# Second layer of a routed block: rows of its second expert by products with one-hot matrices, transposes of each next expert's rows behind the up product

## The chip, the cores and the metric

The kernel runs on all 8 cores of one Trainium2 chip. Each core owns 256 of the 2048 token rows: four cores share a sequence of 1024 tokens, compute the first layer for the whole sequence each for itself, and the attention and the second layer for their own 256 rows. The cores exchange nothing. The metric is the time on the device of the slowest core, in microseconds (us).

## The reference

Three residual steps on `x` of shape (2, 1024, 512) in fp32, each on a layer norm without weights:

```python
x = x + 0.5 * ffn(layernorm(x))
x = x + attention(layernorm(x))          # 16 heads of 32, q/k/v and output projections of 512
x = x + 0.5 * ffn(layernorm(x))          # the same weights as the first ffn

def ffn(h):                              # h: (tokens, 512), 8 experts, inner width 352
    probs = softmax(h @ router_w.T)
    vals, idx = top_k(probs, 2)          # normalised to sum 1
    out = 0
    for e in range(8):
        gate, up = split(h @ gate_up_proj[e].T)
        out += combine[:, e] * ((silu(gate) * up) @ down_proj[e].T)
    return out
```

## The kernel before

The program has five hand-written instruction streams, one per engine, ordered by semaphores; each engine runs its stream in the written order. A routed layer `m` (0 or 1) works on blocks of up to 128 rows of one expert. In the second layer (`m = 1`, this case) there is one block per expert, `blocks.plain[1][0]` to `[7]`; a sweep for overflowing experts follows, which these inputs don't enter.

**Routing and lists.** TensorE's `dispatch(1)` transposes the two tiles of normalised rows, forms the router's logits and a prefix sum, from which VectorE's `route(1)` gives each token its place in the block of each expert (`place`). `mark_rows` (L1377) marks places as one-hot rows per expert, TensorE's `table` (L1923) multiplies them with token numbers, and `list_rows` (L1385 to L1388) turns that into `token_row`, the list by which GpSimd's `gather` (L813) fetches the rows of a block from `h_rows` in device memory into one of three slots of `rows`.

**The first block.** Its rows come without a gather (`rows_slot` is None): VectorE compares the places of expert 0 with 0 to 127 (`in_first`, L1333), and `front_by_products` (L1945) multiplies the two tiles of normalised rows, still on chip, with that one-hot matrix: 4 column chunks x 2 tiles. The result is the transposed block in a bank of PSUM. For other blocks `front` on TensorE (L1935) waits for the gather and makes 4 transposes into the same bank. In both cases ScalarE's `front` (L994) copies the bank to `rowsT_hi`, and VectorE's `front` (L1449) writes the remainder `rowsT_lo`; products are made as hi x hi, hi x lo and lo x hi.

**A round.** `run_blocks` calls `start(i, before)` and `finish(i, before)` for i = 0 to 8 on every engine; `before` is block i-1. The order in a round, per engine, where `front(i+1)` stands where the helper `front_in` puts it:

- TensorE: [`front` of block i+1 if i > 0], `gate(i)` (12 products, waits for `rows_lo` of block i and for the split weights), `back_acts` of block i-1 (3 transposes, L2044), `up(i)` (12 products), [`front` of block 1 if i = 0], `table` of expert i+4, `back_y` of block i-1 (down projection, L2057).
- ScalarE: [`front`], first two chunks of `split_gu` (L940) for expert i+1, silu of `gate(i)` (L1002), `back_acts` copy (L1023), [`front` if i = 0], last two chunks of `split_gu`, copy of the result (L1034).
- VectorE: [`front`], first two chunks of `split_gu` (L1248, the low halves of the weights, each waits for ScalarE's chunk), `mark_rows`, last two chunks, `product(i)` (L1458, silu times up), [`front` if i = 0], `list_rows`.
- GpSimd: `gather` of block i+3, `scatter` (L823) of the result of block i-1; ahead of the rounds `begin` gathers blocks 1 and 2.
- SyncE: loads of the weights of later experts, as their buffers come free.

`split_gu` runs in rounds 1 to 6 only. The function that places `front`, before:

```python
def front_in(i, late):
    return blocks.plain[1][i + 1:i + 2] if late == (i == 0) else []
```

Of the kernel before, what the change touches and what calls it, by code (L numbers as in the profile page):

```python
# [28 lines left out]
ALU = mybir.AluOpType  # L29
# [7 lines left out]
P = 128  # L37
# [11 lines left out]
class Blocks:  # L49
# [8 lines left out]
    def __init__(self, experts, tiles):  # L58
        self.plain, self.sweep = [], []
        self.slot, self.bank, self.rows_slot = {}, {}, {}  # L60
        for m, kb in enumerate(tiles):
            plain = [(m, e, k) for e in range(experts) for k in ((2, 0, 1) if m == 0 else (0,))]
            sweep = [(m, e, k) for e in range(experts) for k in range(2 if m == 0 else 1, kb)]
            for i, b in enumerate(plain):
                self.slot[b], self.bank[b], self.rows_slot[b] = i % 2 if m else b[2], i % 2, i % 3
            if m:

                self.rows_slot[plain[0]] = None
            self.plain.append(plain)
            self.sweep.append(sweep)  # L70
        order = sum(self.plain, [])
        whole = [b for b in order if not self.short(b)]

        self.n = {b: n + 1 for n, b in enumerate(order)}
        self.rows_free = self.before(order, self.rows_slot)
        self.slot_free = self.before(order, self.slot)
        self.bank_free = self.before(order, self.bank)

        self.kept = self.plain[-1][-2:]
        self.own = {b for b in order if b[0:2] == (0, experts - 1)}  # L80
        self.uses, self.rows_uses = self.count(whole, self.slot, self.own), self.count(order, self.rows_slot)
        self.firsts = len(self.plain[0])
# [31 lines left out]
def macaron_block(nc, x, w_gu, w_dn, w_router, w_attn, b_out, consts, key_blocks, h_rows, y_rows, out):  # L114
# [3 lines left out]
    QT = QUERIES // P  # L118
# [135 lines left out]
    with ExitStack() as ctx:  # L254
        def sb(where, name, shape, dt=F32):
            return where.enter_context(nc.sbuf_tensor(name, shape, dt))
# [36 lines left out]
        with ExitStack() as moe:  # L293
# [26 lines left out]
            h_more = sb(moe, "h_more", [P, TT - 4, D])  # L320

            gu_raw += [h_more[:].rearrange("p t d -> p (t d)"), x_sb[:, QT:TT, :].rearrange("p t d -> p (t d)")[:, 0:GU_COLS]]
            in_first, *is_kept = (h_more[:, n, 0:QT * P].rearrange("p (t r) -> p t r", r=P) for n in range(1 + KEPT))
            logits = sb(moe, "logits", [P, TT, NE])
            top = sb(moe, "top", [P, TT, 1])
            shifted = sb(moe, "shifted", [P, TT, NE])
# [30 lines left out]
            kept_in_tile = sb(moe, "kept_in_tile", [P, KEPT, QT])  # L357
            not_used = sb(moe, "not_used", [P, 1])
            not_far = sb(moe, "not_far", [P, 1])
            first_place = sb(moe, "first_place", [P, QT, 1])  # L360
            token_row = sb(moe, "token_row", [P, NE, KBMAX], U32)
            result_row = sb(moe, "result_row", [P, NE, KBMAX], U32)
            beyond_row = sb(moe, "beyond_row", [P, NE], U32)
# [196 lines left out]
            return engine.value_load(counts[0:1, e:e + 1], min_val=0, max_val=TOK)  # L560

        def front_in(i, late):
            return blocks.plain[1][i + 1:i + 2] if late == (i == 0) else []

        def wait_rows_in(engine, b):
            engine.wait_ge(rows_in[blocks.rows_slot[b]], 16 * blocks.rows_uses[b])
# [663 lines left out]
        def _(dve):  # L1230
# [63 lines left out]
            def route(m):  # L1294
# [30 lines left out]
                link(v.scalar_tensor_tensor(out=place[:, ts, :], in0=missed[:, ts, :], scalar=FAR,  # L1325
                                            in1=bank[:, 0:T * NE].rearrange("p (t e) -> p t e", e=NE), op0=ALU.mult, op1=ALU.add))
                if m:
                    v.tensor_copy(first_place[:], place[:, ts, 0:1])
                v.tensor_scalar(block_bits[:, ts, :], place[:, ts, :], P.bit_length() - 1, None, ALU.logical_shift_right)
                link(v.tensor_scalar(row_bits[:, ts, :], place[:, ts, :], P - 1, None, ALU.bitwise_and))  # L1330
                if m:

                    v.tensor_tensor(in_first, first_place[:].to_broadcast([P, QT, P]), iota.unsqueeze(1).to_broadcast([P, QT, P]),  # L1333
                                    ALU.is_equal).then_inc(first_marked, 1)
                v.tensor_copy(in_row[:, ts, :], row_bits[:, ts, :])
                link(v.tensor_copy(block_of[:, ts, :], block_bits[:, ts, :]))
# [6 lines left out]
                                     counts_f[:].unsqueeze(2).to_broadcast([P, NE, KB]), ALU.is_ge))  # L1343
                if m:
                    front(blocks.plain[m][0])
                list_rows(m, 0)
                if m == 0:
                    place_rows(m, slice(1, NE))
# [97 lines left out]
            def front(b):  # L1446
                many = SHORT if blocks.short(b) else P
                dve.wait_ge(rows_hi, blocks.n[b])
                v.tensor_tensor(rowsT(rowsT_lo, b), rows_bank(b)[:, 0:KC * many].rearrange("p (c t) -> p c t", t=many),  # L1449
                                rowsT(rowsT_hi, b).bitcast(F32), ALU.subtract).then_inc(rows_lo, 1)  # L1450
# [382 lines left out]
        def _(pe):  # L1833
# [102 lines left out]
                                      ident[0:many, 0:many])  # L1936
                mm.then_inc(rows_full, 1)

            def front_by_products(b):

                pe.wait_ge(first_marked, 1)
                pe.wait_ge(rows_lo, blocks.n[b] - 1)
                for c in range(KC):
                    for t in range(QT):
                        mm = pe.matmul(ps[:, ROWS_BANK, c * P:(c + 1) * P], h_tile(1, t)[:, c * P:(c + 1) * P], in_first[:, t, :],  # L1945
                                       start=t == 0, stop=t == QT - 1)
                mm.then_inc(rows_full, 1)

# [143 lines left out]
            def start(i, before):  # L2092
                plain = blocks.plain[1]
                for b in front_in(i, False):
                    front(b)
                if i < len(plain):
                    gate(plain[i])
                if i == 0:
                    for e in range(LISTS_BEFORE, FIRST_LISTS[1]):
                        table(1, e)  # L2100
                if before:
                    back_acts(before)
                if i < len(plain):
                    up(plain[i])
                for b in front_in(i, True):
                    front(b)
                for e in table_at(1, i):
                    table(1, e)

# [263 lines left out]
```

## Time and profile before

| | before |
|---|---|
| time, median of 3 runs | 460.02 us (459.14 to 460.8) |
| profiled execution, its own time | 462.03 us |
| its span, slowest core (core 5) | 460.2 us |
| spans of all cores | 449.5 to 460.2 us |
| TensorE busy, slowest core | 410.9 us (89%) |
| VectorE busy | 312.6 us (68%) |
| ScalarE busy | 213.8 us (46%) |
| GpSimd busy | 110.8 us (24%) |

The span runs from the first to the last instruction of a core. In the rows below PE is TensorE's products, PEld its weight loads, DVE VectorE, ACT ScalarE, POOL GpSimd, SP SyncE; L1839 is line 1839 of the kernel. Matmul ends are modelled, so times of single matmuls overlap. The second layer's rounds lie between 384 and 451 us on core 5.

### The profile page before, as it was taken

What the parts mean: (1) busy time and instruction counts of PE and PEld (TensorE: products, weight loads), DVE (VectorE), ACT (ScalarE), POOL (GpSimd) and SP (SyncE); (2) the same over time, 40 slices, a digit from 0 to 9 for tenths busy, and PEclk for the clock granted to TensorE, in tenths of its full rate; (3) what the DMA queues carried; (4) which work ended last, traced back from release to release, by engine and by line L of the source; (5) the groups of instructions that cost most, each with busy time, mean ns of one, the idle gap of its engine ahead of it and who ended that gap; (6) DMA issues with size and microseconds to landing.
All of it is one profiled execution on the core that took longest, in us unless ns stands there. A gap on an engine that the chain in (4) does not pass through costs nothing.

```text
span 460.2 us, 7991 instructions; the slowest of 8 cores (449.5 to 460.2 us)
## 1 busy us (share of the span) xinstructions
PE 410.9 (89%) x2931; PEld 320.7 (70%) x2931; DVE 312.6 (68%) x726; ACT 213.8 (46%) x350; POOL 110.8 (24%) x124
## 2 busy tenths in 40 slices
PE   3887999999999889999898799998988977799995
PEld 3576988988998778587676566665554666677862
DVE  3976557755753737999745377698998764567545
ACT  1734355655553636324421735437566143365730
POOL 0005043344336220000001024152345302033100
PEclk9897999999999989999999899999989999799999
DMA  7983345765765542536613722133860787489222
GB/s 211 339 219 100 131 140 208 255 188 174 240 216 175 206 147 95 180 117 155 115 47 99 173 62 62 44 70 80 255 194 1 204 264 204 49 259 281 88 65 96
DMA packets 23157, 71.43 MB, mean 155 GB/s; under 512 B 4879, under 2 KB 7439, under 8 KB 20546
## 3 DMA queue, kind: packets, MB, share of 16 engines
q1 hardware_dynamic: 18898, 59.11, 43.4%
q0 software_dynamic: 4208, 11.67, 9.3%
q8 instruction: 28, 0.46, 0.4%
q14 instruction: 23, 0.19, 0.2%
HBM read 53.91 MB, written 9.44 MB: 138 GB/s over the span
## 4 chain that ended last, share of the span: by engine, by line
PE 60%; DVE 16%; DMA 9%; issue 5%; SPq 5%; ACT 3%; POOL 1%; DVEq 0%; POOLq 0%; ACTq 0%
PE ps L1839 27%; PE ps L2004 8%; DMA rows<-h_rows,token_row 5%; PE ps L2214 4%; SPq L600 4%; PE ps L2057 3%; PE ps L2186 3%; PE ps L1935 3%; DVE block_max L1688 3%; DMA x_sb<-x 2%; PE ps L2226 2%; DVE gu_lo L1248 2%; DMA pair<-y_rows 1%; PE ps L2291 1%; PE ps L2194 1%
## 5 line engine op out<-in xcount | busy, mean ns | idle before, releaser
L1248 DVE TENSOR_TENSOR gu_lo<-gu_raw,gu_hi 128x704 fp32r<-128x704 f32 (+1 forms) x67 | 55.2, 854 | 27.8 <-ACT gu_hi L940 19.6
L813 POOL DMA_INDIRECT rows<-h_rows,token_row x31 | 35.7, 1152 | 102.0 <-DVE result_row L1388 93.6
L1688 DVE TENSOR_REDUCE block_max<-ps 128x4 f32<-128x512 f32 x64 | 42.2, 686 | 19.4 <-PE ps L2186 18.8
L940 ACT ACTIVATE gu_hi<-gu_raw 128x704 fp32r<-128x704 f32 (+1 forms) x68 | 49.7, 756 | 11.7 <-PE ps L2291 9.3
L1210 ACT ACTIVATE pair<-ps 128x1024 f32<-128x1024 f32 x32 | 32.6, 1022 | 22.9 <-PE ps L2226 22.8
L921 POOL TENSOR_TENSOR x_sb<-x_sb,block_weight 128x256 f32<-128x256 f32 x27 | 20.3, 750 | 76.6 <-DVE block_weight L1731 76.1
L1839 PE MATMUL ps<-rowsT_hi,gu_hi 128*128 128x288 f32 (+1 forms) x192 | 35.5, 308 | 2.2 <-issue 2.2
L823 POOL DMA_INDIRECT y_rows<-y_sb,result_row x20 | 21.2, 1059 | 65.7 <-ACT y_sb L1034 62.3
L1034 ACT ACTIVATE y_sb<-ps 128x512 f32<-128x512 f32 (+1 forms) x29 | 15.0, 521 | 44.7 <-PE ps L2057 22.9
L2004 PE MATMUL ps<-dn_hi,actsT 128*128 128x512 f32 (+3 forms) x102 | 35.8, 408 | 0.0
L1856 PE MATMUL ps<-const 128*128 128x128 f32 x194 | 28.4, 307 | 7.2 <-DVE counts L1648 7.2
L1839 PE MATMUL ps<-rowsT_lo,gu_hi 128*128 128x288 f32 (+1 forms) x192 | 34.5, 302 | 0.4 <-issue 0.4
L2186 PE MATMUL ps<-kst,qst 96*128 96x512 f32 x64 | 28.1, 464 | 6.9 <-DVE block_max L1688 3.6
L1839 PE MATMUL ps<-rowsT_hi,gu_lo 128*128 128x288 f32 (+1 forms) x192 | 33.8, 298 | 0.1
L1856 PEld LDWEIGHTS ps<-const 128*128 128x128 f32 x194 | 26.8, 219 | 7.5 <-DVE counts L1648 7.2
L1449 DVE TENSOR_TENSOR rowsT_lo<-ps,rowsT_hi 128x512 fp32r<-128x512 f32 (+1 forms) x32 | 18.8, 587 | 18.6 <-ACT rowsT_hi L994 18.3
L1839 PEld LDWEIGHTS ps<-rowsT_hi,gu_hi 128*128 128x128 f32 (+1 forms) x192 | 28.4, 185 | 3.5 <-issue 2.6
L1839 PEld LDWEIGHTS ps<-rowsT_lo,gu_hi 128*128 128x128 f32 (+1 forms) x192 | 28.6, 186 | 0.6 <-issue 0.6
L1839 PEld LDWEIGHTS ps<-rowsT_hi,gu_lo 128*128 128x128 f32 (+1 forms) x192 | 28.4, 184 | 0.2 <-issue 0.2
L2186 PEld LDWEIGHTS ps<-kst,qst 96*128 96x128 f32 x64 | 11.8, 188 | 20.7 <-DVE block_max L1688 13.9
L1935 PE MATMUL ps<-const,rows 128*128 128x128 f32 (+1 forms) x124 | 18.6, 274 | 8.5 <-DMA rows<-h_rows,token_row 7.7
L1467 DVE TENSOR_TENSOR acts<-silu,ps 128x288 f32<-128x288 f32 (+1 forms) x24 | 10.9, 453 | 21.4 <-PE ps L1839 12.9
(208 smaller groups left out, 879.0 us busy)
## 6 DMA issues: line engine op xcount, KB each, us to landing
gu_raw<-w_gu SPq DMA_DIRECT2D x14, 1408.0 KB
dn_raw<-w_dn SPq DMA_DIRECT2D x12, 768.0 KB
pair<-y_rows SPq DMA_DIRECT2D x10, 512.0 KB, 5.2
kst<-kT_hi SPq DMA_DIRECT2D x62, 64.0 KB, 2.0
gu_raw<-w_attn SPq DMA_DIRECT2D x3, 1024.0 KB
dn_more<-w_dn SPq DMA_DIRECT2D x4, 768.0 KB, 11.2
x_sb<-w_gu SPq DMA_DIRECT2D x2, 1408.0 KB, 9.1
x_sb<-x SPq DMA_DIRECT2D x4, 512.0 KB, 7.8
```

What stands on the lines that cost most here:

```text
L813: nc.gpsimd.indirect_dma_start(out=rows[0:rows_of_block, slot, :], out_offset=None, in_=h_rows, in_offset=bass.IndirectOffsetOnAxis(ap=tok ...
L823: nc.gpsimd.indirect_dma_start(out=y_rows, out_offset=bass.IndirectOffsetOnAxis(ap=result_row[:, e, k:k + 1], axis=0), in_=y_sb[:, slot, : ...
L921: nc.gpsimd.tensor_tensor(weight_total[:, g % 2, :], weight_total[:, g % 2, :], block_weight[:, step % 2, :], ALU.add).then_inc(totals_add ...
L940: nc.scalar.activation(gu_hi[:, j % 2, cols], gu_raw[place][:, cols], ACT.Copy).then_inc(gu_hi_done, 1)
L1210: nc.scalar.activation(probsT[:, step % 2, :, :].rearrange("p h q -> p (h q)"), ps[:, banks, :].rearrange("p b q -> p (b q)"), ACT.Exp, sc ...
L1248: v.tensor_tensor(gu_lo[:, j % 2, cols], gu_raw[raw_place(j)[0]][:, cols], gu_hi[:, j % 2, cols].bitcast(F32), ALU.subtract).then_inc(gu_l ...
L1688: v.tensor_reduce(block_max[:, q, half * HALF_BLOCKS:(half + 1) * HALF_BLOCKS, h], bank.rearrange("p (j k) -> p j k", k=P), AX.X, ALU.max) ...
L1839: mm = pe.matmul(to, lhs(c, a), rhs(c, b), start=n == 0, stop=n == len(parts) - 1)
L1856: pe.matmul(ps[:, bank, 0:P], ident, ident, start=True, stop=True)
L1935: mm = pe.transpose(rows_bank(b)[:, c * many:(c + 1) * many], rows[0:many, slot, c * P:(c + 1) * P], ident[0:many, 0:many])
L2004: mm = pe.matmul(ps[0:SHORT if k == 2 else P, Y_BANKS[k], :], wide_acts(actsT_lo if a else actsT_hi, c)[:, PLACE[k]], (dn_lo if b else dn_ ...
L2186: mm = pe.matmul(bank, qst[0:STACK, g * HG + h, q * P:(q + 1) * P], kst[0:STACK, g % 2, h, half * BANK:(half + 1) * BANK], start=True, sto ...
```

## The change

Block 1 of the second layer (expert 1) now also gets its rows by products: it has no slot in `rows` and so no gather, VectorE writes a second one-hot matrix `in_second` behind the first block's `front`, and TensorE's `front_by_products` takes the matrix and the count of marks to wait for. It stands where the transposes of block 1 stood, behind `up(0)`. And `front_in` gives the late place in every round: on TensorE the transposes of block i+1 stand behind `up(i)`, on ScalarE the copy behind the copy of the activations of block i-1, on VectorE the low half behind `product(i)`.

```diff
-                self.rows_slot[plain[0]] = None
+                self.rows_slot[plain[0]] = self.rows_slot[plain[1]] = None
...
-            in_first, *is_kept = (h_more[:, n, 0:QT * P].rearrange("p (t r) -> p t r", r=P) for n in range(1 + KEPT))
+            in_first, in_second, *is_kept = (h_more[:, n, 0:QT * P].rearrange("p (t r) -> p t r", r=P) for n in range(2 + KEPT))
...
         def front_in(i, late):
-            return blocks.plain[1][i + 1:i + 2] if late == (i == 0) else []
+            return blocks.plain[1][i + 1:i + 2] if late else []
...
                 if m:
-                    v.tensor_copy(first_place[:], place[:, ts, 0:1])
+                    v.tensor_copy(first_place[:], place[:, ts, 0:2])
...
-                    v.tensor_tensor(in_first, first_place[:].to_broadcast([P, QT, P]), iota.unsqueeze(1).to_broadcast([P, QT, P]),
+                    v.tensor_tensor(in_first, first_place[:, :, 0:1].to_broadcast([P, QT, P]), iota.unsqueeze(1).to_broadcast([P, QT, P]),
                                     ALU.is_equal).then_inc(first_marked, 1)
...
                 if m:
                     front(blocks.plain[m][0])
+                    v.tensor_tensor(in_second, first_place[:, :, 1:2].to_broadcast([P, QT, P]), iota.unsqueeze(1).to_broadcast([P, QT, P]),
+                                    ALU.is_equal).then_inc(first_marked, 1)
                 list_rows(m, 0)
...
-            def front_by_products(b):
+            def front_by_products(b, marks=in_first, marked=1):
 
-                pe.wait_ge(first_marked, 1)
+                pe.wait_ge(first_marked, marked)
                 pe.wait_ge(rows_lo, blocks.n[b] - 1)
                 for c in range(KC):
                     for t in range(QT):
-                        mm = pe.matmul(ps[:, ROWS_BANK, c * P:(c + 1) * P], h_tile(1, t)[:, c * P:(c + 1) * P], in_first[:, t, :],
+                        mm = pe.matmul(ps[:, ROWS_BANK, c * P:(c + 1) * P], h_tile(1, t)[:, c * P:(c + 1) * P], marks[:, t, :],
                                        start=t == 0, stop=t == QT - 1)
...
                 for b in front_in(i, True):
-                    front(b)
+                    if i:
+                        front(b)
+                    else:
+                        front_by_products(b, in_second, 2)
```

## Rows read from the trace of the kernel before

**Rows 1.** Spans of cores: core, its span, its mean granted clock

```profile
core 4: 459.8 us, clock 0.981
core 5: 460.2 us, clock 0.970
```

**Rows 2.** Chain that ended last, core 5, second layer: start us, us, what

```profile
387.27 7.09 DMA rows<-h_rows,token_row
...
395.51 3.34 PE ps L1839 x12
...
399.19 1.93 PE ps L1839 x12
...
414.01 12.20 DMA rows<-h_rows,token_row
```

**Rows 3.** Timeline of TensorE, core 5: start us, us, instruction, idle before

```profile
379.35 2.02 PE L1945 MATMUL ps<-h_more,h_sb 128*128 128x128 f32 x16 [0.49 <-issue]
...
386.50 0.88 PE L1839 MATMUL ps<-gu_hi,rowsT_hi 128*128 128x352 f32 x4
...
404.09 0.88 PE L1839 MATMUL ps<-gu_hi,rowsT_hi 128*128 128x352 f32 x4
...
406.32 0.89 PE L1839 MATMUL ps<-gu_hi,rowsT_hi 128*128 128x352 f32 x4
...
408.33 0.25 PE L1923 MATMUL ps<-token,at_row 128*128 128x2 bf16 x4
...
411.10 0.60 PE L1935 MATMUL ps<-const,rows 128*128 128x128 f32 x4
411.46 0.88 PE L1839 MATMUL ps<-gu_hi,rowsT_hi 128*128 128x352 f32 x4
...
442.89 0.89 PE L1839 MATMUL ps<-gu_hi,rowsT_hi 128*128 128x352 f32 x4
```

**Rows 4.** Timeline of ScalarE, core 5

```profile
381.41 0.60 ACT L994 ACTIVATE rowsT_hi<-ps 128x512 fp32r<-128x512 f32 x1 [7.64 <-PE ps L1945]
...
404.43 0.59 ACT L994 ACTIVATE rowsT_hi<-ps 128x512 fp32r<-128x512 f32 x1
404.90 1.48 ACT L940 ACTIVATE gu_hi<-x_sb 128x704 fp32r<-128x704 f32 x2
```

**Rows 5.** Timeline of VectorE, core 5

```profile
382.12 0.69 DVE L1449 TENSOR_TENSOR rowsT_lo<-ps,rowsT_hi 128x512 fp32r<-128x512 f32 x1 [1.09 <-ACT rowsT_hi L994]
...
383.05 0.75 DVE L1377 TENSOR_TENSOR at_row<-in_row,const 128x256 bf16<-128x256 f32 x2
...
405.73 1.69 DVE L1248 TENSOR_TENSOR gu_lo<-x_sb,gu_hi 128x704 fp32r<-128x704 f32 x2
...
407.89 1.70 DVE L1248 TENSOR_TENSOR gu_lo<-x_sb,gu_hi 128x704 fp32r<-128x704 f32 x2
409.50 0.52 DVE L1458 TENSOR_TENSOR acts<-silu,ps 128x352 f32<-128x352 f32 x1
409.94 0.15 DVE L1385 TENSOR_SCALAR is_second<-ps 128x2 f32<-128x2 f32 x1
```

**Rows 6.** Timeline of core 0, VectorE and the TensorE instruction it releases

```profile
391.97 0.69 DVE L1449 TENSOR_TENSOR rowsT_lo<-ps,rowsT_hi 128x512 fp32r<-128x512 f32 x1 [1.87 <-ACT rowsT_hi L994]
...
392.81 0.94 PE L1935 MATMUL ps<-const,rows 128*128 128x128 f32 x4 [1.43 <-DVE rowsT_lo L1449]
```

**Rows 7.** Timeline of TensorE, core 4

```profile
379.43 2.02 PE L1945 MATMUL ps<-h_more,h_sb 128*128 128x128 f32 x16 [0.50 <-issue]
...
441.60 0.89 PE L1839 MATMUL ps<-gu_hi,rowsT_hi 128*128 128x352 f32 x4
```

**Rows 8.** Stretches, cores 5, 5, 4: length, PE busy, granted clock, DMA

```profile
226.30:232.00 5.70, 3.56 (x15) 1.00 0.40 101
333.70:341.00 7.30, 5.26 (x41) 0.77 0.94 266
...
450.20:456.00 5.80, 3.73 (x9) 1.00 0.02 4
```

More of the change, by code:

```diff
@@ L359, in macaron_block @@
             not_far = sb(moe, "not_far", [P, 1])
-            first_place = sb(moe, "first_place", [P, QT, 1])
+            first_place = sb(moe, "first_place", [P, QT, 2])
             token_row = sb(moe, "token_row", [P, NE, KBMAX], U32)
```

## The prediction, made before the changed kernel was run

> **What bounds the kernel now.** I read the cores' spans first, then the chain that ended last in order of time, then the timelines of TensorE, ScalarE and VectorE in the second layer. The profiled execution took 462.03 us; its slowest core spans 460.2 us, so 1.8 us lie around the span, and the median of the runs shown is 460.02 us. I make the sum as a difference on the profiled spans and add it to the median. Core 5 (460.2) and core 4 (459.8) end last and almost together [rows 1], so what happens to both matters.
>
> In the second layer the chain is almost all TensorE, with one large exception at the head: 7.09 us of a gather into `rows` from `h_rows` [rows 2]. That is the gather of block 2. Block 1's gather stands ahead of it on GpSimd's queue, TensorE sits in front of the transposes of both, and the wait leaves the engine at its lower clock: the twelve products of gate 1 take 3.34 us, those of up 1 only 1.93 us [rows 2]. After that a round repeats with TensorE never idle: gate at 404.09, three transposes of activations, up at 406.32, table at 408.33, down projection, the next block's transposes at 411.10, next gate at 411.46 [rows 3]. A round is 411.46 - 404.09 = 7.37 us. So two questions decide: how much of the head goes, and whether the new place of the transposes still feeds the next gate in time.
>
> **Part 1, the head.** Removed: one gather on GpSimd and its 256 KB, four transposes of block 1, and the wait of TensorE's queue for that gather (gate 1, the activations and up 1 are queued behind it). Added: sixteen products of the kind that make block 0's rows, 2.02 us [rows 3], and a second marking on VectorE. The marking has 256 elements per partition like the marks of the expert tables, of which two in a row take 0.75 us, so I cost it at 0.37 us [rows 5]; it stands ahead of the list and marks for which TensorE's second table waits, with gate 0 queued behind that, so I count all of it on the path. The copy of two columns in place of one costs nothing that a row shows.
>
> From the start of block 0's products (S = 379.35 on core 5) to up 0 is 386.50 - 379.35 = 7.15 us [rows 3], with the marking 7.52. An up product holds the queue for 408.33 - 406.32 = 2.01 us [rows 3], so block 1's products start at S + 9.53 and end at S + 11.55. From there I follow block 0's own rows: ScalarE starts its copy 0.04 us after the products (379.35 + 2.02 = 381.37, then 381.41) [rows 3, 4], VectorE starts the low half 0.71 us after that and takes 0.69 us [rows 4, 5]. From the end of such a low half to TensorE's next instruction is 392.81 - (391.97 + 0.69) = 0.15 us on core 0 [rows 6]. Gate 1 starts at S + 11.55 + 0.04 + 0.71 + 0.69 + 0.15 = S + 13.1, that is at 392.45 on core 5. Before, its products stand at 395.51 and at the lower clock [rows 2]. What is late next is this copy and subtraction, no longer a transfer. Block 2's rows are now wanted behind up 1, 4.24 us into that round (below), at 396.7; they landed at 387.27 + 7.09 = 394.4 even with block 1's gather ahead [rows 2].
>
> **Part 2, the moved transposes.** Six rounds (i = 1 to 6) change. On TensorE the four transposes of block i+1 go from ahead of gate i to behind up i: nothing added or removed, but the next gate now follows after one table and one down projection. Between up's end at 408.33 and the next transposes at 411.10 that cover is 2.77 us [rows 3]. What has to fit is the copy on ScalarE and the low half on VectorE.
>
> Both are issued from queues that keep program order, and I read what now stands around them. On ScalarE the copy moves behind silu and the activations' copy, ahead of the **second pair** of the next expert's weight chunks (`split_gu`, chunks 2 and 3). On VectorE the low half moves behind `product(i)`, and in front of `product(i)` stands the subtraction for that same second pair, which waits for ScalarE's pair. So ScalarE's pair waits for TensorE's transposes, VectorE's pair for ScalarE's, and the rows' low half is behind all of it. Step by step, from gate's start: gate and the activations' transposes 406.32 - 404.09 = 2.23, up 2.01, so the transposes start at 4.24 [rows 3]. They take 0.60 us [rows 3], and ScalarE starts at 4.86 with a hand-over of 0.02. Copy to the weight pair: 404.90 - 404.43 = 0.47. Pair to VectorE's pair: 405.73 - 404.90 = 0.83. VectorE's pair to `product`: 409.50 - 407.89 = 1.61. `product` to the next: 409.94 - 409.50 = 0.44. The low half 0.69 [rows 4, 5]. To the gate 0.15 [rows 6]. Sum: 4.24 + 0.62 + 0.47 + 0.83 + 1.61 + 0.44 + 0.69 + 0.15 = 9.05 us; with the hand-over uncertain by 0.1 either way I use 9.04. Against 7.37 this is a new wait of 1.67 us ahead of each of gates 2 to 7, a little longer in rounds without a table, since the table is part of the cover. `product(i)` is late too, but what waits for it (the activations' transposes of round i+1) is queued behind gate i+1 anyway.
>
> Later transfers don't become the bound. SyncE's weight loads wait for VectorE's second pair, which ends 7.85 us into the round in place of 5.5, and a load is wanted three rounds later. The slowest one in the chain runs 12.20 us from its start at 414.01 [rows 2]; the gathers hang on the down projections as before, and block 6's would start near 411.6 and land near 424, wanted at 392.45 + 4 x 9.04 + 4.24 = 432.9.
>
> **Sum.** Up 7 starts 2.23 us after gate 7. Core 5: 379.35 + 13.1 + 6 x 9.04 + 2.23 = 448.9 against 442.89 [rows 3]: +6.0. Core 4: 379.43 + 13.1 + 54.24 + 2.23 = 449.0 against 441.60 [rows 7]: +7.4. Behind up 7 nothing changes. The ends are 460.2 + 6.0 = 466.2 and 459.8 + 7.4 = 467.2 [rows 1]; the slowest core is 7.0 us later.
>
> **TensorE's clock** is an open cost. A wait can take the engine from 2.4 to 1.2 GHz, and one such stretch costs 3.34 - 1.93 = 1.4 us [rows 2]. Below nothing it can't be, since the rounds of before are at full clock. From above it is 6 x 1.4 = 8.4 us. Nearest rows: a stretch with 7.30 - 5.26 = 2.04 us without products lost the clock (0.77 granted), one with 2.14 us kept it (1.00), one on core 4 with 2.07 us too [rows 8], so near 2.1 us either can happen. My waits are shorter, 1.7 us and a little more, so I take the low end; but two cores at the top have six such waits each, and I take half of one loss, 0.7 us. Forecast: 460.02 + 7.0 + 0.7 = **467.7 us**.
>
> The Trainium skill ("TensorE: Matmul & The Clock Gate", section "HAM oscillation — how this bites in real kernels") describes a loop whose every round waits and starts cold again, so that the step is paid each round and not once. By it the rounds here could cost up to the 8.4 us above; rows 8 speak against every round, and it is a rival.
>
> **Rivals.**
> *The clock falls in two rounds or more.* For it: waits that recur every 9 us, and a drop after 2.04 us [rows 8]. Against: the waits are shorter than that one. Two losses give 467.0 + 2.8 = 469.8, three 471.2, all six 475.4.
> *The cover holds, and only the head's gain is left (faster).* Without the weight pair between, copy, low half and hand-over are 0.62 + 0.71 + 0.69 + 0.15 = 2.2 us from the transposes, under the cover of 2.77 us; the point from which it decides is rows ready 7.37 us into the round. Then up 7 on core 4 is at 379.43 + 13.1 + 6 x 7.37 + 2.23 = 439.0 against 441.60, 2.6 us sooner, and its span 457.2; core 5 would end at 456.2. The slowest core is 3.0 us sooner: 457.0 us. Against it stands the order of the two queues, which the timelines show: VectorE's second pair at 407.89 stands ahead of `product` at 409.50 [rows 5].
> *The wait is there but under half as long* (0.6 us a round, one chunk's worth of the pair hidden): 6 x 0.6 less the head's 3 us, within 460 to 462.
> *The change doesn't do what it says:* block 2's gather takes the place of block 1's as a wait. It would have to land after 396.7, 2.3 us later than it did behind another gather; then the head's gain is lost and the end is near 470.
>
> **How the numbers follow.** Forecast with none or one clock loss 0.61; two losses or more 0.22; cover holds 0.07; half wait 0.05; late gather 0.05. A measurement of this kernel can tell about 0.3%, 1.4 us, from no change. Slower: 0.61 + 0.22 + 0.05 and half of the half-wait case, 0.90; same 0.03; faster 0.07. The range: a low end of 465.0 (wait 1.3 us in place of 1.67, no clock loss) and a high end of 471.5 (three losses); it leaves out the faster case, the half wait and four losses or more.
>
> **What would show it.** Gate 1 some 13 us behind block 0's products, with no wait for a DMA ahead of it; rounds of 9 us; a wait of TensorE ahead of each of gates 2 to 7 ended by `rowsT_lo` of VectorE; VectorE's second weight pair ended by ScalarE and starting after the transposes. Rounds near 7.4 us would make the prediction wrong at part 2, a first gate at 395 at part 1, and a granted clock under 1.00 in several rounds would show the first rival.

## The result, and the profile after

| | before | after |
|---|---|---|
| time, median of 5 runs each | 460.60 us | 473.00 us |
| ratio, 95% interval | | 1.0237 (1.0198 to 1.0277) |
| profiled execution, its own time | 462.03 us | 473.0 us |
| span of the slowest core | 460.2 us (core 5) | 471.1 us (core 6) |
| spans of all cores | 449.5 to 460.2 us | 460.5 to 471.1 us |

The change makes the kernel 2.4% slower. The direction was forecast, the size was not: 473.0 us stands above the 467.7 us of the forecast and above the range's end of 471.5. One of the five executions of the changed kernel, at 498.62 us, fell in a slow state in which six cores had a mean granted clock of 0.91 or less; the ratios and all means over executions leave such executions out, and the median of the other four is 472.04 us.

In the changed kernel the wide products of gate and up have the line L1841, products with a one-hot matrix L1947, transposes L1937, the low half of the rows L1451, `product` L1460. The page of after (slowest core, core 6), its part 1 and one group of its part 5:

```profile
PE 418.6 (89%) x2943; PEld 327.0 (69%) x2943; DVE 312.1 (66%) x727; ACT 213.7 (45%) x350; POOL 109.7 (23%) x123
...
L1841 PE MATMUL ps<-gu_hi,rowsT_hi 128*128 128x352 f32 x64 | 15.0, 357 | 10.6 <-DVE rowsT_lo L1451 10.1
```

The busy times of VectorE, ScalarE and GpSimd are those of before within 1.1 us; TensorE's is 7.7 us more, on a core with a mean granted clock of 0.960 against 0.970 on core 5 of before. What is new is the last number: ahead of the first products of gates and ups TensorE was idle for 10.6 us, 10.1 of them until the rows' low half was written.

TensorE on core 5 of after, which answers to [rows 3] (start us, us, instruction, idle before):

```profile
377.48 2.02 PE L1947 MATMUL ps<-h_more,h_sb 128*128 128x128 f32 x16 [0.49 <-issue]
...
381.99 0.25 PE L1925 MATMUL ps<-token,at_row 128*128 128x2 bf16 x4 [1.18 <-DVE at_row L1379]
382.78 1.51 PE L1841 MATMUL ps<-gu_hi,rowsT_hi 128*128 128x352 f32 x4 [0.54 <-issue]
...
386.54 0.88 PE L1841 MATMUL ps<-gu_hi,rowsT_hi 128*128 128x352 f32 x4
...
388.54 1.95 PE L1947 MATMUL ps<-h_more,h_sb 128*128 128x128 f32 x16
...
391.90 0.90 PE L1841 MATMUL ps<-gu_hi,rowsT_hi 128*128 128x352 f32 x4 [1.33 <-DVE rowsT_lo L1451]
...
400.90 0.91 PE L1841 MATMUL ps<-gu_hi,rowsT_hi 128*128 128x352 f32 x4 [1.36 <-DVE rowsT_lo L1451]
...
403.16 0.89 PE L1841 MATMUL ps<-gu_hi,rowsT_hi 128*128 128x352 f32 x4
...
405.18 0.60 PE L1937 MATMUL ps<-const,rows 128*128 128x128 f32 x4
...
405.72 2.82 PE L2059 MATMUL ps<-dn_raw,acts 128*128 128x512 f32 x6
409.90 0.43 PE L1841 MATMUL ps<-gu_hi,rowsT_hi 128*128 128x352 f32 x1 [1.36 <-DVE rowsT_lo L1451]
```

The head first. There is no wait for a DMA any more: block 1's products follow up 0 at 388.54 and gate 1 stands at 391.90, 14.42 us behind block 0's products. A round is 409.90 - 400.90 = 9.00 us in place of 7.37, with a wait of 1.36 us in it. Who is late shows on the two other engines, ScalarE (first fence, answers to [rows 4]) and VectorE (second fence, [rows 5]) of the same core and round:

```profile
405.82 0.60 ACT L994 ACTIVATE rowsT_hi<-ps 128x512 fp32r<-128x512 f32 x1 [1.79 <-PE ps L1937]
406.31 1.46 ACT L940 ACTIVATE gu_hi<-x_sb 128x704 fp32r<-128x704 f32 x2
```

```profile
407.12 1.69 DVE L1248 TENSOR_TENSOR gu_lo<-x_sb,gu_hi 128x704 fp32r<-128x704 f32 x2 [4.02 <-ACT gu_hi L940]
408.74 0.52 DVE L1460 TENSOR_TENSOR acts<-silu,ps 128x352 f32<-128x352 f32 x1
409.17 0.68 DVE L1451 TENSOR_TENSOR rowsT_lo<-ps,rowsT_hi 128x512 fp32r<-128x512 f32 x1
```

ScalarE sat 1.79 us until the transposes were done and only then began the second pair of weight chunks; VectorE sat 4.02 us for that pair, and the rows' low half stands behind it. The copy that the low half needs had been there since 406.42.

Stretches of core 5 of after (length, then busy time of TensorE, its weight loads, VectorE, ScalarE, GpSimd, each with its count; then granted clock, DMA share and GB/s):

```profile
382.78:386.54 3.76, 3.76 (x20) 3.62 (x21) 0.25 (x1) 0.00 (x0) 0.00 (x0) 0.55 0.02 4
...
400.90:409.90 9.00, 7.64 (x41) 5.80 (x41) 4.95 (x11) 4.75 (x9) 2.35 (x2) 1.00 0.79 283
...
427.90:436.90 9.00, 7.45 (x37) 5.62 (x37) 4.33 (x7) 4.76 (x9) 1.73 (x2) 1.00 0.04 14
```

The second row is a round with a table, the third one without: 9.00 us both, since the chain over ScalarE and VectorE sets the end, and the idle part grows from 1.36 to 1.55 us. The granted clock is 1.00 in both. The first row is gate 0 with its tables: it lies at 0.55, near the 1.2 GHz level, and takes 3.76 us.

To compare kernels without the part ahead of the second layer, I take for each core the stretch from the first of block 0's products (S) to the first of the products that put the last block's results into token order (L2305, after: L2310); behind those 7.6 us remain on nearly every core. Mean over the eight cores, with gate 1's place behind S, and the earliest and latest S of the cores:

| kernel, profiled execution | S to last products | gate 1 behind S | S |
|---|---|---|---|
| before (the one predicted from) | 71.0 (core 4: 72.8, core 5: 73.3) | 12.6 to 15.8, mean 14.2 | 374.1 to 379.9 |
| before, second execution | 71.0 | 12.3 to 15.9, mean 13.9 | 372.4 to 383.1 |
| after | 79.9 | 14.4 on six cores, 12.9 on two | 373.8 to 383.5 |
| after, second execution | 79.9 | 14.4 on five cores, 12.8 to 13.1 on three | 372.6 to 383.0 |

The change adds 8.9 us to this stretch on the mean core.

### The profile page after: what moved, and what is told of

It reads as the page before. It is cut to its first block and busy times, and to the rows that moved or that the text cites. A ratio compares the mean times of both kernels' runs of the same rounds, so it can differ in the third digit from the quotient of the medians.

```text
span 471.1 us, 8014 instructions; the slowest of 8 cores (460.5 to 471.1 us)
## 1 busy us (share of the span) xinstructions
PE 418.6 (89%) x2943; PEld 327.0 (69%) x2943; DVE 312.1 (66%) x727; ACT 213.7 (45%) x350; POOL 109.7 (23%) x123
## 5 line engine op out<-in xcount | busy, mean ns | idle before, releaser
L813 POOL DMA_INDIRECT rows<-h_rows,token_row x30 | 34.2, 1140 | 106.4 <-DVE result_row L1390 97.7
L823 POOL DMA_INDIRECT y_rows<-y_sb,result_row x20 | 22.2, 1112 | 71.0 <-ACT y_sb L1034 68.6
L1841 PE MATMUL ps<-rowsT_hi,gu_hi 128*128 128x288 f32 (+1 forms) x192 | 36.3, 313 | 2.6 <-issue 2.6
L1858 PE MATMUL ps<-const 128*128 128x128 f32 x194 | 31.8, 331 | 6.9 <-DVE counts L1650 6.9
L1858 PEld LDWEIGHTS ps<-const 128*128 128x128 f32 x194 | 30.1, 242 | 7.2 <-DVE counts L1650 6.9
L1841 PE MATMUL ps<-rowsT_lo,gu_hi 128*128 128x288 f32 (+1 forms) x192 | 34.5, 302 | 0.4 <-issue 0.4
L1841 PE MATMUL ps<-rowsT_hi,gu_lo 128*128 128x288 f32 (+1 forms) x192 | 34.4, 303 | 0.0
L1841 PEld LDWEIGHTS ps<-rowsT_hi,gu_hi 128*128 128x128 f32 (+1 forms) x192 | 29.2, 189 | 4.0 <-issue 2.9
L1841 PEld LDWEIGHTS ps<-rowsT_lo,gu_hi 128*128 128x128 f32 (+1 forms) x192 | 28.7, 186 | 0.7 <-issue 0.7
L1841 PEld LDWEIGHTS ps<-rowsT_hi,gu_lo 128*128 128x128 f32 (+1 forms) x192 | 28.8, 186 | 0.0
L994 ACT ACTIVATE rowsT_hi<-ps 128x512 fp32r<-128x512 f32 (+1 forms) x32 | 16.2, 505 | 24.7 <-PE ps L1937 13.2
L1841 PE MATMUL ps<-gu_hi,rowsT_hi 128*128 128x352 f32 x64 | 15.0, 357 | 10.6 <-DVE rowsT_lo L1451 10.1
```

The lines of the kernel that those rows point to most:

```text
L813: nc.gpsimd.indirect_dma_start(out=rows[0:rows_of_block, slot, :], out_offset=None, in_=h_rows, in_offset=bass.IndirectOffsetOnAxis(ap=tok ...
L823: nc.gpsimd.indirect_dma_start(out=y_rows, out_offset=bass.IndirectOffsetOnAxis(ap=result_row[:, e, k:k + 1], axis=0), in_=y_sb[:, slot, : ...
L994: nc.scalar.activation(rowsT(rowsT_hi, b), rows_bank(b)[:, 0:KC * many].rearrange("p (c t) -> p c t", t=many), ACT.Copy).then_inc(rows_hi, 1)
L1841: mm = pe.matmul(to, lhs(c, a), rhs(c, b), start=n == 0, stop=n == len(parts) - 1)
L1858: pe.matmul(ps[:, bank, 0:P], ident, ident, start=True, stop=True)
```

## The experiments

**Both kernels again, and each half alone.** The first two runs repeat the kernel before and the changed kernel.

> The kernel before, unchanged, for the spans of its cores in several executions. The changed kernel's slowest core ended 10.9 us after the slowest core of before, though its second layer (from the first block's products to the last products) takes only 7.2 us longer; the other 3.7 us lie ahead of the changed part. Theory chance: cores reach the second layer some us apart in every program, and the slowest core is whichever came late, so here too the slowest core lies 2 to 6 us behind the median core in some executions; ratio 1.00. Rival layout: the changed program makes one core late ahead of the second layer; then the cores of this kernel stay within 3 us of their median in every execution.

> The changed kernel, unchanged, on the same chip. Both theories: rounds of 9.0 us, a median core some 7 us behind that of before, ratio 1.018 to 1.028. Theory chance: the late core is another one, or less late, and the slowest ends 468 to 473 us. Rival layout: core 6 is again the late one, by 4 us or more, and the slowest ends at 471 us or later each time.

Measured: the kernel before 463.32 us against 462.31 us of its own runs beside it, ratio 1.0034 (1.0002 to 1.0065); the changed kernel 472.59 us, ratio 1.0229 (1.0178 to 1.0279). The second and the fourth row of the table above are these. So the loss repeats, and a ratio within 0.3% of one says nothing here, as the first run shows with the same kernel on both sides. In the second execution of before cores 4 and 5 take 73.3 and 73.2 us but end at 456.4 and 455.8; the core that ends last is core 2 with 461.6, 6.3 us behind the median core, at 70.9 us of stretch and with the latest S, 383.1. In that of the changed kernel it is core 0 with 470.6, again with the latest S, 383.0, and not core 6; in ten executions of the changed kernel five different cores end last, so this is chance and not the layout of the changed program. In all four executions of the table the core with the latest S ends last (in the first of before core 6, level with core 5). S is set ahead of the second layer, and which core has the latest differs from one execution to the next.

*Products for block 1 alone*, the transposes of later blocks ahead of their gate as before (edit against the changed kernel):

```diff
-            return blocks.plain[1][i + 1:i + 2] if late else []
+            return blocks.plain[1][i + 1:i + 2] if late == (i == 0) else []
```

> The second block's rows by products alone; the transposes of blocks 2 to 7 stay ahead of the gate. Theory (the waits come from the moved transposes alone): rounds of 7.2 to 7.4 us without a wait in front of the gates, gate 1 some 13 us behind the first block's products (14.4 where the clock falls at gate 0), the second layer 2.5 to 4.5 us shorter than before on the late cores, 456 to 458 us, ratio 0.990 to 0.996. Rival (products of the second block, or the marking for them, cost the time): rounds unchanged too but the head as long as in the changed kernel with no gain, 460 to 463 us.

Measured: 462.30 us, ratio 1.0011 (0.9982 to 1.0040); 70.1 us on the mean core, 0.9 less than before. No gate from 2 to 7 has a wait ahead of it, as expected, but the 456 to 458 us were missed: the stretch gained less than the 2.5 to 4.5 us of the theory, and the time is that of the rival. TensorE of core 1:

```profile
387.01 1.95 PE L1947 MATMUL ps<-h_more,h_sb 128*128 128x128 f32 x16
...
390.46 0.63 PE L1937 MATMUL ps<-const,rows 128*128 128x128 f32 x4 [1.43 <-DVE rowsT_lo L1451]
390.85 0.88 PE L1841 MATMUL ps<-gu_hi,rowsT_hi 128*128 128x352 f32 x4
```

The wait for the gather is gone, but TensorE now waits 1.43 us for copy and subtraction of block 1 ahead of block 2's transposes, and gate 1 is queued behind both: 13.3 us behind S here, 13.4 on core 5, and 14.8 to 15.1 on the six cores that also lose the clock at gate 0 or up 0.

*The late place alone*, block 1 gathered and nothing marked for it (edit against the kernel before):

```diff
-            return blocks.plain[1][i + 1:i + 2] if late == (i == 0) else []
+            return blocks.plain[1][i + 1:i + 2] if late else []
```

> The transposes of blocks 2 to 7 behind the up product alone; the second block's rows come by its gather as before. Theory: six rounds of 9.0 us with a wait of 1.36 to 1.55 us ahead of gates 2 to 7, ended by VectorE's low half; and since gate 1 no longer stands behind the gather of block 2, the head gains nearly what the changed kernel gains: 467 to 472 us, ratio 1.015 to 1.026, within 2 us of the changed kernel. Rival (the waits need the products): rounds of 7.4 us and 457 to 460 us.

Measured: 471.13 us, ratio 1.0214 (1.0172 to 1.0256); 79.2 us on the mean core, 8.2 more than before. TensorE of core 4:

```profile
384.19 0.66 PE L1935 MATMUL ps<-const,rows 128*128 128x128 f32 x4 [0.16 <-DMA rows<-h_rows,token_row]
...
386.25 0.93 PE L1839 MATMUL ps<-gu_hi,rowsT_hi 128*128 128x352 f32 x4 [1.33 <-DVE rowsT_lo L1449]
...
404.33 0.90 PE L1839 MATMUL ps<-gu_hi,rowsT_hi 128*128 128x352 f32 x4 [1.36 <-DVE rowsT_lo L1449]
...
413.32 0.90 PE L1839 MATMUL ps<-gu_hi,rowsT_hi 128*128 128x352 f32 x4 [1.36 <-DVE rowsT_lo L1449]
```

The rounds of 9 us and their wait are those of the whole change, so the loss comes with the late place. And the gather of block 1 costs only 0.16 us here, 1.3 at most on the other cores: that gate 1 no longer stands behind block 2's transposes is enough to take the long wait away, without any product.

**Where in the two queues the late place hurts.** First ScalarE: the second weight pair ahead of the copy (this edit and the next are against the changed kernel).

```diff
-                for b in front_in(i, True):
-                    front(b)
                 if gu and gu[1][2:]:
                     split_gu(gu[0], gu[1][2:])
+                for b in front_in(i, True):
+                    front(b)
```

> The changed kernel with one step moved on ScalarE: the second pair of weight chunks stands ahead of the copy of the next block's rows, where it was behind it. Theory (the waits come from the order of ScalarE's and VectorE's queues, in which the second pair waits for the transposes and the low half of the rows for the pair): the pair is issued 3 us earlier, VectorE's pair and product no longer stand behind the transposes, the rows are ready 2.2 us after the transposes and under the cover of 2.77 us. Rounds go from 9.00 to 7.2 to 7.4 us, TensorE's wait ahead of gates 2 to 7 goes from 1.36 to under 0.2 us, and from the first block's products to the last products is 69 to 70.5 us in place of 79.9 on the mean core: 461 to 462.5 us, ratio 0.997 to 1.003 to the kernel before. Rival (the late place itself is too late, whatever the order of the weight work): rounds stay over 8.5 us and the time stays near 472.

Measured: 461.27 us, ratio 0.9988 (0.9952 to 1.0025); 69.5 us on the mean core. A round on core 0, three engines together:

```profile
405.21 1.47 ACT L940 ACTIVATE gu_hi<-x_sb 128x704 fp32r<-128x704 f32 x2
...
406.04 1.69 DVE L1248 TENSOR_TENSOR gu_lo<-x_sb,gu_hi 128x704 fp32r<-128x704 f32 x2 [0.18 <-ACT gu_hi L940]
...
406.49 0.60 PE L1937 MATMUL ps<-const,rows 128*128 128x128 f32 x4
...
407.12 0.60 ACT L994 ACTIVATE rowsT_hi<-ps 128x512 fp32r<-128x512 f32 x1 [0.44 <-PE ps L1937]
...
407.65 0.51 DVE L1460 TENSOR_TENSOR acts<-silu,ps 128x352 f32<-128x352 f32 x1
...
408.08 0.68 DVE L1451 TENSOR_TENSOR rowsT_lo<-ps,rowsT_hi 128x512 fp32r<-128x512 f32 x1
...
409.28 1.20 PE L1841 MATMUL ps<-gu_hi,rowsT_hi 128*128 128x352 f32 x4
```

The pair begins before the transposes, VectorE's pair runs beside them, the low half ends at 408.76 and the gate follows at 409.28 with no wait. The round is 7.37 us again (the gate before stands at 401.91), and no core waits ahead of gates 2 to 7. One step moved on one engine takes 79.9 to 69.5 us, more than the 8.9 us that the change cost: the late place was not too late, the weight pair stood in its way.

Then VectorE alone: `product` and low half ahead of its second pair, ScalarE as in the change.

```diff
-                if gu and gu[1][2:]:
-                    split_gu(gu[0], gu[1][2:])
                 if i < len(plain):
                     product(plain[i])
                 for b in front_in(i, True):
                     front(b)
+                if gu and gu[1][2:]:
+                    split_gu(gu[0], gu[1][2:])
```

> The changed kernel with one step moved on VectorE: product and the low half of the rows stand ahead of the second pair of weight chunks; ScalarE keeps its order, copy of the rows ahead of the pair. Theory: the rows' low half is then ready 2.2 us after the transposes, but the gate also waits for the weights of its expert, and their second pair still starts behind the copy: it ends near 7.85 us into the round, or later behind the low half. Rounds of 8.0 to 8.2 us, a wait of 0.5 to 0.8 us ahead of each of gates 2 to 7, ended now by the weights' low half and no longer by the rows' low half; 73 to 75 us from the first block's products to the last products. Rival (only the low half's place matters): rounds of 7.4 us, 69 to 70 us. Rival (the queue's order on VectorE doesn't matter): 9.0 us, 80 us.

Measured: 74.1 us on the mean core, 466.90 us in its one time. Core 1:

```profile
406.33 0.90 PE L1841 MATMUL ps<-gu_hi,rowsT_hi 128*128 128x352 f32 x4 [0.38 <-issue]
...
411.93 0.69 DVE L1451 TENSOR_TENSOR rowsT_lo<-ps,rowsT_hi 128x512 fp32r<-128x512 f32 x1 [0.49 <-ACT rowsT_hi L994]
...
412.61 1.69 DVE L1248 TENSOR_TENSOR gu_lo<-gu_raw,gu_hi 128x704 fp32r<-128x704 f32 x2
...
414.40 0.88 PE L1841 MATMUL ps<-gu_hi,rowsT_hi 128*128 128x352 f32 x4 [0.38 <-issue]
```

The rows are ready at 412.62, the gate starts at 414.40, 0.10 us behind the end of the weights' low half: rounds of 8.0 to 8.1 us, bound by the weights. So ScalarE's order is the cause (undone there, the whole loss goes), and VectorE's queue passes it on (undone there alone, 5.8 of the 8.9 us).

**The clock at gate 0.** The second marking stands on VectorE ahead of the marks for TensorE's table 1, and that table waits 1.18 us in after; without the marking, in the runs with block 1 gathered, 0.85 us. First, the marking moved on VectorE behind `shifted`, past the marks of the second table:

```diff
-                    v.tensor_tensor(in_second, first_place[:, :, 1:2].to_broadcast([P, QT, P]), iota.unsqueeze(1).to_broadcast([P, QT, P]),
-                                    ALU.is_equal).then_inc(first_marked, 1)
                 list_rows(m, 0)
...
                                 ALU.subtract).then_inc(shifted_ready, 1)
+                if m:
+                    v.tensor_tensor(in_second, first_place[:, :, 1:2].to_broadcast([P, QT, P]), iota.unsqueeze(1).to_broadcast([P, QT, P]),
+                                    ALU.is_equal).then_inc(first_marked, 1)
                 list_rows(m, FIRST_LISTS[m] - 1)
```

> The changed kernel with the marking of the second expert moved on VectorE behind the marks of the second table, off the path of that table. Theory (the marking lengthens TensorE's wait before table 1 and so takes its clock at gate 0): the wait before table 1 goes from 1.19 back to 0.85 us, gate 0 and up 0 run at 2.4 GHz on nearly all cores, gate 1 stands 13 us behind the first block's products in place of 14.4, and from these to the last products is 78.2 to 78.8 us on the mean core in place of 79.9. Rival (the clock falls for the whole head's waits, not for that 0.34 us): the half clock stays at gate 0 on most cores and 79.5 to 80 us.

Measured: 468.87 us in its one execution, 78.8 us on the mean core; gate 1 at 12.5 to 12.7 us behind S on seven cores, 14.3 on the one whose clock still fell at gate 0. Core 5:

```profile
379.26 0.25 PE L1926 MATMUL ps<-token,at_row 128*128 128x2 bf16 x4 [0.85 <-DVE at_row L1380]
380.04 0.90 PE L1842 MATMUL ps<-gu_hi,rowsT_hi 128*128 128x352 f32 x4 [0.53 <-issue]
```

Second, the marking left where the change has it, and the wait filled with four more warm-up products, whose results nobody reads:

```diff
-    WARM_TABLES, WARM_FRONTS = ((10, 8, 10), (8, 3, 5)), (0, 4, 2, 4)
+    WARM_TABLES, WARM_FRONTS = ((10, 8, 10), (8, 3, 9)), (0, 4, 2, 4)
```

> The changed kernel with four more products without a use between tables 0 and 1 on TensorE (nine in place of five), where it otherwise waits 1.19 us. They fill the wait and move nothing else. Theory (clock): gate 0 starts where it did, 5.3 us behind the first block's products, and it and up 0 run at 2.4 GHz on all cores; gate 1 at 13.0 us in place of 14.4; 78.5 to 79 us from the first block's products to the last products in place of 79.9. Rival (the delay comes from work on VectorE, not from the clock): no change of gate 1's place.

Measured: 471.14 us in its one execution; gate 0 still 5.3 us behind S, its first products 0.90 us in place of 1.51, gate 1 at 12.8 to 13.0 us on all eight cores, 78.7 us on the mean core. Core 5:

```profile
380.21 0.25 PE L1925 MATMUL ps<-token,at_row 128*128 128x2 bf16 x4 [0.29 <-DVE at_row L1379]
381.00 0.90 PE L1841 MATMUL ps<-gu_hi,rowsT_hi 128*128 128x352 f32 x4 [0.54 <-issue]
```

Nothing else moved, so the 1.5 us between 12.9 and 14.4 are the clock's, and the marking brought it about. The other traces agree: where table 1 waits 1.18 to 1.19 us, as after the marking, the clock fell at gate 0 or up 0 on 26 of 40 cores (five executions, 3 to 6 of eight in each); where it waits 0.85, on 2 of 40.

**Versions that might beat both.** *Late place and ScalarE's pair first, block 1 gathered* (the second and the third diff together):

> The moved transposes alone (the second block's rows are gathered as before), with ScalarE's second pair of weight chunks ahead of the copy of the next block's rows. It tells what the products are worth once the rounds no longer wait. Theory (the head's gain comes from the place of block 2's transposes, which no longer stand ahead of gate 1, and hardly from the products): rounds of 7.1 to 7.4 us, 68.3 to 69.3 us from the first block's products to the last products on the mean core, against 69.5 with the products and 71.0 before: ratio 0.993 to 0.998 to the kernel before. Rival (the products carry the gain): 71 us or more, ratio 1.00.

Measured: 462.68 us, ratio 0.9994 (0.9964 to 1.0024); 68.4 us on the mean core, as small as the theory has it, while the ratio doesn't show it and lies above the theory's. With the products it was 69.5: on the mean core of these two executions they cost 1.1 us, not gain. TensorE of core 5, the core with the longest wait for the gather:

```profile
388.73 0.66 PE L1935 MATMUL ps<-const,rows 128*128 128x128 f32 x4 [1.58 <-DMA rows<-h_rows,token_row]
...
390.80 1.54 PE L1839 MATMUL ps<-gu_hi,rowsT_hi 128*128 128x352 f32 x4 [1.33 <-DVE rowsT_lo L1449]
```

Even there gate 1 stands 13.0 us behind S, where the products put it with the clock kept.

*Products, pair first, marking behind `shifted`, three more warm-up products:*

> The changed kernel with three steps: ScalarE's second pair of weight chunks ahead of the copy of the next block's rows, the second marking behind the marks of the second table, and three more products without a use between tables 0 and 1 on TensorE. Theory (the three causes add): no half clock at gate 0, gate 1 at 12.6 us behind the first block's products on every core, rounds of 7.1 to 7.4 us: 68.0 to 68.7 us from the first block's products to the last products in place of 71.0 before, 2.3 to 3 us less on the whole: ratio 0.993 to 0.996. Rival (the slowest core, set ahead of the second layer, hides it): ratio 0.997 to 1.001.

Measured: 461.63 us, ratio 0.9971 (0.9939 to 1.0003); 68.8 us on the mean core, gate 1 at 12.5 to 12.6 us on every core. The head is as the theory says, the whole stretch 0.1 us over its range (three cores fell to the low clock near the end), and the ratio doesn't tell the theory from the rival.

*The same, with the second block's products between gate 0 and up 0, and its low half ahead of the first `product`:*

```diff
+                if i == 0:
+                    front_by_products(plain[1], in_second, 2)
                 if i < len(plain):
                     up(plain[i])
```

> As the kernel with the three steps, and the second block's products stand on TensorE between gate 0 and up 0, its low half on VectorE ahead of the first product. The copy and the subtraction of block 1 then lie beside up 0, and TensorE's wait of 1.33 us ahead of gate 1 goes. Theory: gate 1 at 11.2 to 11.6 us behind the first block's products, 66.7 to 67.5 us from these to the last products, 3.5 to 4.3 us less than before: ratio 0.990 to 0.993. Rival (block 2's gather is then late): a wait of TensorE for rows ahead of the transposes of block 2 that takes the 1.1 us back.

Measured: 460.45 us, ratio 0.9946 (0.9921 to 0.9970); 68.5 us on the mean core and gate 1 at 12.35 us on core 0, so both miss. Neither the theory nor the rival had the reason, the marking that I had moved back. Core 0:

```profile
389.61 2.05 PE L1950 MATMUL ps<-h_more,h_sb 128*128 128x128 f32 x16 [1.04 <-DVE h_more L1358]
```

*The marking behind the marks of the fourth table*, where VectorE sat 2.10 us waiting for TensorE:

```diff
                     mark_rows(m, e)
+                    if m and e == FIRST_LISTS[m] - 1:
+                        v.tensor_tensor(in_second, first_place[:, :, 1:2].to_broadcast([P, QT, P]), iota.unsqueeze(1).to_broadcast([P, QT, P]),
+                                        ALU.is_equal).then_inc(first_marked, 1)
```

> As the kernel with the early products (second block's products between gate 0 and up 0), with the second marking behind the marks of the fourth table, where VectorE waits about 2 us for TensorE, in place of behind the shifted logits. It tells whether the 1.04 us that TensorE waited for the late marking ahead of those products was what was left of the head. Theory: no wait ahead of the products; ScalarE is then next late, whose exponentials and table loads end some 10.15 us behind the first block's products, and gate 1 stands at 11.6 to 11.8 us (12.35 with the late marking, 12.6 with the products behind up 0); 67.6 to 68.2 us from the first block's products to the last products, ratio 0.991 to 0.995. Rival (the wait only moves to another part of the head): gate 1 at 12.3 us again.

Measured: 459.93 us against 462.45 of before, ratio 0.9931 (0.9891 to 0.9970); 67.1 us on the mean core, below the 67.6 expected at the least. Core 5, where S is 376.88:

```profile
384.05 2.03 PE L1950 MATMUL ps<-h_more,h_sb 128*128 128x128 f32 x16
385.83 0.89 PE L1844 MATMUL ps<-gu_hi,rowsT_hi 128*128 128x352 f32 x4
...
388.21 0.91 PE L1844 MATMUL ps<-gu_hi,rowsT_hi 128*128 128x352 f32 x4
```

No wait ahead of the products, and gate 1 at 388.21 - 376.88 = 11.3 us, a little sooner than expected. This version is faster than the kernel before, by 0.7% (0.3 to 1.1%), and so than the changed one.

## Why the prediction was wrong in size

**Part 2 was right in its chain and in its round.** The forecast had rounds of 9.04 us and a wait ended by `rowsT_lo`; they are 9.00 us on every core, with TensorE idle for 1.36 us with a table and 1.55 without, ahead of each of gates 2 to 7. The wait itself was put at 1.67 us; the rest of what the round grew by shows as busy time of TensorE, 7.64 us in a round with a table. The reason given, ScalarE's pair behind the transposes, VectorE's pair behind ScalarE's and the low half behind both, is what the two runs on the queues' order show: undone on ScalarE, the round falls to 7.37 us; undone on VectorE alone, only to 8.0. The Trainium skill ("TensorE: Matmul & The Clock Gate", section "Architectural detail: the array is 16× 32×32, not 1× 128×128") calls the queues of ScalarE and VectorE strictly first in, first out, and the trace agrees: VectorE sat in front of the pair until 407.12, though the copy for the low half behind it was there from 406.42. The rival "the cover holds" fell for the change; its condition, no weight pair between, holds in the first of those runs, and there the rows are ready 6.85 us into the round, under its 7.37. The gather of block 2 was in time, as worked out.

**Part 1 was right only where the clock held.** Gate 1 was put 13.1 us behind S; it stands at 12.9 and 13.0 on two cores, on the other six at 14.4. The marking was costed at 0.37 us of delay (0.33 measured: table 1 waits 1.18 us in place of 0.85), but not as a wait behind which TensorE falls to 1.2 GHz at gate 0 or up 0.

**The clock was mis-placed.** I put half a loss, 0.7 us, into the six waits of the rounds. None of those, 48 over eight cores, lost the clock; the loss sat at gate 0 and up 0, 1.5 us on six cores, behind waits of 1.18 and 0.54 us, together shorter than the idle time in any stretch of [rows 8]. The rival of two or more losses in the rounds did not come about, and the loop of the Trainium skill ("TensorE: Matmul & The Clock Gate", section "HAM oscillation — how this bites in real kernels") that I weighed there, in which every round waits and starts cold, is not what these rounds do.

**The step that failed is the sum**: "+6.0" on core 5, "+7.4" on core 4, "the slowest core is 7.0 us later". The term in it that was mis-sized is the gain of the head. With gate 1 at S + 13.1 the sum counts it as 2.2 us on core 4 and 2.7 on core 5, where gate 1 stood at 15.3 and 15.8. On the mean core gate 1 stood at 14.2 and 13.9 us in the two executions of before, and stands at 14.0 and 13.9 in the two of the changed kernel: the head gains 0.2 us or nothing. Two things took the gain. The two cores were chosen because they ended last in one execution, and they have long heads (in the second execution too, 15.9 and 14.9, where they don't end last); core 6, which ended with core 5 at 460.2, is not in the sum. And the clock took 1.5 us on six of eight cores. The mean core takes 71.0 us before, not 72.8 or 73.3, and from there the difference is 8.9 and not 7.0 us. That the latest S in that execution, 379.9, was early against 383.0 to 383.5 in the three others made it look as if the long heads decided the end.

For the changed kernel the same sum came out near, in part by luck: with +7.4 and +6.0 it puts the stretch of cores 4 and 5 at 80.2 and 79.3 us, and the mean core takes 79.9. There up 7 starts 0.7 us later than forecast (S + 70.3 in place of 69.6), and what follows it takes 0.5 us less than on those two cores before (9.7 in place of 10.2).

Of the 5.3 us that the forecast missed, 1.9 are this step, of which the 0.7 added for the clock covered a part (1.2 left), though for a loss in another place, and 0.6 are the kernel before, 460.60 beside the change in place of 460.02.

**What stays open** is a part of the rest, 3.5 us by the medians (12.4 us apart, the mean cores' stretches 8.9), of which 1.0 goes with the median of 472.04. By the ratios the kernels lie 460.60 x 0.0237 = 10.9 and, in the second comparison, 462.31 x 0.0229 = 10.6 us apart, with low ends of 460.60 x 0.0198 = 9.1 and 462.31 x 0.0178 = 8.2 us, beside the 8.9. That the slowest of eight cores loses more than the mean one doesn't show: in the second comparison the spans of 6 executions of the changed kernel and 21 of before give 465.57 - 455.82 = 9.75 us for the mean core and 470.13 - 460.19 = 9.94 us for the slowest. Why the span of the mean core grows by some 0.8 us more than its stretch, which two traces of each kernel give, wasn't tried.

## What to carry to other kernels

When a step is moved in one engine's order, read on every other engine what its new place stands in front of: a weight copy that needed nothing of the step waited for it here, and cost more than the step's own gain, until the two were exchanged on one queue. Take the difference that an edit makes from the mean of the cores over the stretch it touches, in more than one execution, and not from the core that happened to end last. And count work added in front of a waiting TensorE twice, as delay and as a clock that may fall behind it: the marking cost 0.33 us as delay here and 1.5 us as clock on six of eight cores, and in the last version, where it stands in a wait of VectorE and three more warm-up products fill TensorE's own wait, gate 0 stands where it did before and all eight cores keep their clock.

## What the runs showed that I had not expected

- Waits of 1.18 to 1.19 us and then 0.53 to 0.68 us, between tables and gate 0, cost TensorE its full clock at gate 0 or up 0 on 26 of 40 cores, six of eight in the first execution of the changed kernel; with 0.85 and 0.53 to 0.70 us it fell on 2 of 40, with 0.29 and 0.54 on none of eight. Waits of 1.36 to 1.55 us in rounds of 9.00 us never did, in 48 of 48.
- The start of the second layer differs between cores by up to 10.6 us (372.4 to 383.1 us in one execution of the kernel before), more than anything that this change moves.
